# One fused transformer block on eight cores: a new fixed order of the stages on every engine

## The chip, the cores and the metric

The kernel runs on the eight cores of one Trainium2 chip. Each core computes two of the sixteen sequences of the batch by itself. The metric is the device time of the slowest core, in microseconds (us), as the median of several runs.

## The reference

What has to be computed, for x of 16 x 1024 x 256 and a conditioning vector c (16 x 256):

```
mod = (silu(c) @ wmod) -> sa, ca, ga, sb, cb, gb      (ga, gb kept away from zero)
h = layernorm(x) * (1 + ca) + sa
x = x + ga * (causal attention of h, 16 heads of width 16, then @ w_proj + b_proj)
h = layernorm(x) * (1 + cb) + sb
gate, up = fp4(h) @ fp4(w_gate).T, fp4(h) @ fp4(w_up).T      (inner width 704)
x = x + gb * (fp4(silu(gate) * up) @ fp4(w_down).T)
```

The attention's softmax runs over up to 1024 keys. fp4(...) rounds blocks of 16 values to the eight sizes of a 4-bit format, with one scale for each block, and goes back to fp32.

## The kernel before

Each core has two sequences, b = 0 and 1. **Attention** goes over segments of 512 queries (`sg` 0 and 1 of sequence 0, 2 of sequence 1); the last 512 queries are two segments of 256 (`sg` 3 and 4). In a segment there are four groups `g` of four heads, and in a group the key blocks `kb` of 128 keys up to the diagonal. One key block is a step. TensorE (pe) makes its scores in one or two units (line 1748, the stage `scores`, letter s), ScalarE (act) takes the exponential of each unit (line 1239), GpSimd (pool) cuts the triangle in blocks on the diagonal (line 1061), and TensorE multiplies by the values (line 1768, stage `values`, letter v), summing into the one PSUM bank psY. At a group's end ScalarE copies psY out (line 1246, `y_out`, y), SyncE moves the rows into place with five DMAs (lines 965 and 966), VectorE (dve) takes reciprocals of the sums (line 1445, `y_recip`, y), SyncE moves those too (line 973, `y_recip`, e), and for each two groups VectorE scales them (lines 1458 and 1461, `y_norm`, n). Two rings matter: psS holds two score units, so a unit waits for the exponential two units back (line 1744); prob holds two steps, so an exponential waits for the values two steps back (line 1237). A values stage waits for its exponentials and masks (lines 1762 and 1763).

**The rest** runs between the attention's stages. For the second norm, 256 tokens at a time (a pair): `proj` (p), `ln2_stats`, `ln2` (l; VectorE's part is line 1482), `x_quant`, `x_round`, `x_dequant`, and the transpose `xq_T` (line 1789). For the feed-forward, 128 tokens at a time (a tile t): `gate` (g) and `up` (u) twice each (products at line 1705; ScalarE's tanh at 1273, VectorE's 1522 and 1533), `h_scale`, `h_abs`, `h_round`, `h_dequant` (line 1116), two transposes `hq_T` (h, line 1818) and `down` (d). Products at line 1705 use one of three PSUM banks of psW in turn; a bank is free again when VectorE has read it. At the start the three feed-forward weights are quantized and transposed (`w_scale`, `w_abs`, `w_round`, `w_T`), among the first groups. The front half of each 512 tokens is `ln1`, `h_T` (T), `qk` (q) and `v` (V), with the copies of q and k into place by `stack` (SyncE, line 947).

**What sets the order.** Every engine runs its own list of stages, in order, and waits on semaphores inside them. The lists are the strings of `ORDER` (lines 55 to 79), one letter for one stage of that name; `Order.run` (line 100) takes, for each letter, the next stage of that name, and asserts that the lists can be walked to the end. `every_stage` (line 657) issues them. So nothing but these strings says which stage stands ahead of which on an engine. On SyncE, which has waits of its own (a load of gates or norms into `rows`, line 903, waits until VectorE has done with the old ones, lines 907 and 912), everything behind a waiting stage waits as well.

**Two passes.** The exponentials are taken without the row maximum. A check at the end (letters c, e, f; `check` and `flag`, which stores one number to DRAM) says whether all sums were in range. If not, every engine runs its list a second time with `row_max` (letter r) put in: TensorE makes the scores once more, and VectorE, ScalarE and SyncE find and place the maximum. In the first pass the letter r issues nothing: `row_max` is put among the stages of the second pass only. Its place in the strings is checked all the same, by the dependencies in `attention(sg)`:

```
ready = add('pe', b, 'row_max', (sg, g), add_to + exp_units[-1:])
for e in ('dve', 'act', 'sp'):
    ready = add(e, b, 'row_max', (sg, g), [ready])
```

and the first scores of the group come after SyncE's `row_max`.

Of the kernel before, what the change touches and what calls it, by code (L numbers as in the profile page):

```python
# [53 lines left out]

ORDER = {
    "pe": (
        "TTqqmjVrVossqssvsqTvsrTsvsvVssvsvsvrssqvssvsqsvvrwsswvsVsvsvsvwrsvssqwssvvssqssvsvsTssvwTwvwsvwr"
        "ssvVsVssvqsqvswvsswsvsswwvsvsrssvpvspssvsvqsvssqTssvxsvssgvuTrgusvvsgssugvsvssuVssvsvsxsvssvhhrv"
        "ssgvsqssvdVvhshvrusqvsdgsspvssvuvrgsuvsspssqvvgsursvshqvssxvsshvgruvvsdssvvssvghsvhvurgssvdvsvss"
        "vuvsgruvssvsvvsxhvsspvhgudgvrvssuvshvsshvvsgugvrvssdsvusvsvxhhvvssgsvpurvvssgudsvvsvsvshhgvvssdu"  # L60
        "hrghsvvudssvvxspsvvsgvvsuhsgurvssvhgsvusvvgssvuvvsdshxhvvgudguhhgupgudhxhgcugudhhgugudhhdhhd"),
    "act": (
        "pnTTqqnVrVsvsqssvvsqvsrTTbysssssbsrssyssqbsqVsrwsswybssVsnsbrwsvssqyssvbssqswsssTswsTswrwwbvsyss"
        "vVsVbqssqwsssssswwwssrnvsyssslssqsxsssqsXsTsgslgrTssyxgsssasgsVsssssXssrahssyhvsgvqssVhsrvhqsssy"
        "sgssrlgsassysqvsgvsrxshsqyssXshsraglsysssshgsxhryvsssgsavssrgsyssasXhsshglgrsysshsahsgsrgysxssss"
        "XhhassgsrsgsylssashshgsxsrhhgsyssXasssgslhgsrssyhagsxsgsssshXayhgghhaglgxhXhgaghhagghhahh"),
    "dve": (
        "amiTTaqqMrOqqrcTTWcarWcyqWrqycwwWcrWcwqqWwcwynTyrTwwwWcWqaqwnwrywptpwlxFXyqtqQgrulTgxuTsgXuognus"
        "QrhohgyqdrhuhyqndpgtursgoulpqxrgXyuythqQsrhogyludxnghruhXsygdnroyugusohQphtgdurlgushohgryxudXgus"
        "QhnhgoyruptgusldohhxgydyurXhhgusnQodptgulygurhsxhoggunXuysdhQhogudyguhhnspteogluxguXDdhQshfgougu"  # L70
        "sdhhogugusdhhoHdhhdR"),
    "pool": (
        "nantssssssssssssssssssnssssssssssssssssssssssnsssssssssssesesslssdssxsssslssssdsssxsoshsssssssss"
        "osshssrsessrsssslsesossshssdxssssssloshsssrsdsxsssrsosshsessoshsslsssrossshdrxssssesossslhosrsss"
        "shsssrdxseosshlsssrssdossshsxssssrohreolhrohrohrr"),
    "sp": (
        "ooLsssrssrsosyrsysrwsysrSesysesasersoensylsrlsdysesrelsysrsyresestylsrysaryrseneysreseytslryryre"
        "yetleryrdteleyreyetylettft"),
}


class Order:
# [11 lines left out]
    def add(self, engine, b, name, unit, after=(), bank_until=None):  # L94
        key = (engine, b, name) + unit
        self.stages[key] = (list(after), bank_until)
        self.queues[engine].setdefault(name, []).append(key)
        return key
# [31 lines left out]
def make_plan(B, T, C, FF):  # L130
# [184 lines left out]
    def attention(sg):  # L315
        b, q, many = SEGMENTS[sg]
        hf = q // HALF
        for g in range(NG):
            add_to = know(*(('sp', b, 'stack', g, ten, h) for ten in range(2) for h in range(hf + 1)))
            ready = add('pe', b, 'row_max', (sg, g), add_to + exp_units[-1:])  # L320
            for e in ('dve', 'act', 'sp'):
                ready = add(e, b, 'row_max', (sg, g), [ready])
            for kb in range(last_block(sg) + 1):
                first, w = queries(sg, kb)
# [108 lines left out]
    for b in range(B):  # L433
        for hf in range(NH):
            front(b, hf)
            stacks_of(b, hf)
            if b + hf == 0:
                weights_prepared()
            for sg, (b_, q, many) in enumerate(SEGMENTS):
                if (b_, q // HALF) == (b, hf):  # L440
                    attention(sg)
                    for p in range(q // (2 * P), (q + many) // (2 * P)):
                        pair(b, p)
                        tile(b, 2 * p)
                        tile(b, 2 * p + 1)
# [1449 lines left out]
```

How the kernel before makes its waits and increments, by code:

```python
        def at_least(eng, s, value):  # L628
            if value > 0:
                eng.wait_ge(s, value)
# [231 lines left out]
            def load_x(n, hf):  # L863
                if n:
                    sp.wait_ge(v_spread, v_spread_at(n - 1, NG - 1, hf) + 1)
                tiles = slice(hf * HT, (hf + 1) * HT)
                sp.dma_start(x_norm[:, tiles, :], x[n % B, hf * HALF:(hf + 1) * HALF, :].rearrange(
                    "(t p) c -> p t c", p=P)).then_inc(x_loaded[hf], 16)
# [18 lines left out]
            def load_down(n):  # L888
                sp.wait_ge(attn_lo, 2 * CC)
                sp.dma_start(raw_down[:, :, 0:FF], w_down.rearrange("(k p) n -> p k n", p=P)).then_inc(
                    loaded["wdown"], 16)
# [1 line left out]
            def store_rows(n):  # L894
                sp.wait_ge(rows_made, ROWS_OPS)
                sp.dma_start(mod_dram, row_mods).then_inc(mod_stored, 16)
                sp.wait_ge(mod_stored, 16)
# [32 lines left out]
            def stack(n, g, ten, hf):  # L930
                u = g // 2
                wait_bank(sp, read, n, ("qk", u, ten, hf))
                if ten == 0 and n * NH + hf:
                    ago = n * NH + hf - 1
                    last = last_segment(ago // NH % B, ago % NH)
                    sp.wait_ge(scored, units_to(step_of(ago // NH, last, g, last_block(last)) + 1))
                if ten == 1 and n:
                    last = last_segment((n - 1) % B)
                    sp.wait_ge(scored, units_to(step_of(n - 1, last, g, last_block(last)) + 1))
```

## Time and profile before

| what | value |
|---|---|
| median of 3 runs | 402.19 us (401.48 to 402.24) |
| the profiled execution's own time | 402.23 us |
| its span, slowest core (7) | 400.2 us |
| spans of the eight cores | 394.4 to 400.2 us |
| TensorE busy, share of the span | 346.1 us, 86% |
| VectorE busy | 280.3 us, 70% |
| ScalarE busy | 253.5 us, 63% |
| GpSimd busy | 205.5 us, 51% |
| DMA, share of 16 engines | 27.4% in SyncE's queue |

The span runs from the first to the last instruction of a core; the time is that of the slowest core with some 2 us around it. In the rows, PE is TensorE, PEld its weight loads, ACT ScalarE, DVE VectorE, POOL GpSimd, SP SyncE and SPq its DMA issues. Busy shares are averages over stretches with different limits.

### The profile page before, as it was taken

Reading aid. Unit: us, or ns where it says so; the run is one execution under the profiler, and the core shown is the slowest. Engines: PE = TensorE matmul, PEld = TensorE weight load, DVE = VectorE, ACT = ScalarE, POOL = GpSimd, SP = SyncE. Lnnn points to the kernel's source line nnn. Section 1 sums busy time; section 2 is a strip of 40 time slices with the busy share of each in tenths; the row PEclk is TensorE's granted clock in tenths of the full one; section 3 lists DMA queues with packets and bytes.
Section 4 is the critical chain, followed back from the end, with each engine's and each line's share of the span. In section 5 each row is a group of like instructions: output and inputs, shape, how many; then the busy total and the mean of one; then the engine's idle time right before and its main releaser. Section 6 shows DMA issues by size and latency. Waiting matters only on the chain. (4 is left out here: it accounts for less than half of the span.)

```text
span 400.2 us, 7852 instructions; the slowest of 8 cores (394.4 to 400.2 us)
## 1 busy us (share of the span) xinstructions
PE 346.1 (86%) x2611; PEld 229.3 (57%) x2611; DVE 280.3 (70%) x554; ACT 253.5 (63%) x390; POOL 205.5 (51%) x322
## 2 busy tenths in 40 slices
PE   0599779889999999899998999999999999668851
PEld 0588334444534465466655665776776667557741
DVE  5542484758875868534886887879898897898970
ACT  1633857899988988864766777587566674223220
POOL 8340353603135426683797659466576648442610
PEclk9986977999999999999999999999999999959996
DMA  7944441645435240332232333001002001100001
GB/s 191 296 94 88 90 137 30 163 85 144 111 68 155 42 106 16 68 68 71 78 81 57 80 71 80 4 11 57 9 3 67 8 9 35 30 0 27 2 28 34
DMA packets 27573, 27.95 MB, mean 70 GB/s; under 512 B 8678, under 2 KB 19588, under 8 KB 27524
## 3 DMA queue, kind: packets, MB, share of 16 engines
q1 hardware_dynamic: 27524, 27.36, 27.4%
q8 instruction: 23, 0.38, 0.4%
q14 instruction: 26, 0.21, 0.2%
HBM read 10.30 MB, written 2.11 MB: 31 GB/s over the span
## 5 line engine op out<-in xcount | busy, mean ns | idle before, releaser
L1239 ACT ACTIVATE prob<-psS 128x1024 f32<-128x1024 f32 (+2 forms) x160 | 146.2, 942 | 37.2 <-PE psS L1748 29.5
L1061 POOL TENSOR_SCALAR_AFFINE_SELECT prob<-prob 128x128 f32<-128x128 f32 (+1 forms) x176 | 69.0, 419 | 71.1 <-ACT prob L1239 70.4
L1768 PE MATMUL psY<-prob,v_ones 128*17 128x256 f32 (+1 forms) x960 | 83.7, 433 | 10.0 <-POOL prob L1061 8.2
L1705 PE MATMUL psW<-wgu,xqT 128*128 128x352 f32 x384 | 75.5, 340 | 10.0 <-DVE tanh_g L1522 6.3
L1705 PEld LDWEIGHTS psW<-wgu,xqT 128*128 128x128 f32 x384 | 62.1, 192 | 21.4 <-issue 9.3
L1748 PE MATMUL psS<-qst,kst 64*128 64x256 f32 (+1 forms) x480 | 69.2, 365 | 2.3 <-ACT prob L1239 1.0
L1748 PEld LDWEIGHTS psS<-qst,kst 64*128 64x128 f32 x480 | 37.3, 187 | 51.3 <-issue 28.2
L1705 PE MATMUL psW<-wdown,hqT 128*128 128x256 f32 x272 | 38.3, 297 | 3.9 <-DVE hqT L1555 2.2
L1705 PEld LDWEIGHTS psW<-wdown,hqT 128*128 128x128 f32 x272 | 35.9, 203 | 6.6 <-DVE hqT L1551 4.1
L1768 PEld LDWEIGHTS psY<-prob,v_ones 128*17 128x17 f32 x960 | 17.3, 96 | 38.5 <-POOL prob L1061 13.7
L1705 PE MATMUL psW<-hT,wqkv 128*128 128x512 f32 x96 | 29.1, 444 | 2.8 <-DVE hT L1431 2.8
L814 DVE SCALAR_TENSOR_TENSOR arena<-arena,by_blocks 128x704 f32<-128x704 f32 (+1 forms) x30 | 29.9, 995 | 1.0
L1118 POOL TENSOR_TENSOR arena<-arena,h_scales 128x64 f32<-128x64 f32 (+1 forms) x30 | 28.0, 933 | 2.3
L1282 ACT ACTIVATE hqT<-psW 128x384 fp32r<-128x384 f32 x32 | 15.1, 490 | 18.0 <-PE psW L1818 17.9
L824 DVE SCALAR_TENSOR_TENSOR arena<-step,arena 128x704 f32<-128x704 bf16 (+1 forms) x22 | 21.3, 968 | 6.3 <-ACT step L819 6.2
L1273 ACT ACTIVATE tanh_g<-psW 128x352 f32<-128x352 f32 x32 | 14.9, 465 | 16.9 <-PE psW L1705 16.8
L1116 POOL TENSOR_TENSOR arena<-arena,h_step 128x704 f32<-128x704 f32 x15 | 23.0, 1531 | 5.0 <-DVE arena L824 4.3
L1105 POOL TENSOR_SCALAR h_step<-step 128x704 bf16<-128x704 bf16 x15 | 15.6, 1041 | 18.8 <-ACT step L819 17.9
L1705 PEld LDWEIGHTS psW<-hT,wqkv 128*128 128x128 f32 x96 | 18.7, 208 | 11.3 <-issue 7.3
L809 DVE TENSOR_REDUCE by_blocks<-arena 128x44 f32<-128x704 f32 (+1 forms) x30 | 23.6, 786 | 1.6
L1551 DVE TENSOR_TENSOR hqT<-psW,hqT 128x384 fp32r<-128x384 f32 (+1 forms) x32 | 15.2, 485 | 11.8 <-ACT hqT L1282 11.8
L803 POOL TENSOR_TENSOR x_res<-x_res,dn_gated 128x256 f32<-128x256 f32 x15 | 11.8, 786 | 19.5 <-DVE dn_gated L1563 19.4
(143 smaller groups left out, 496.5 us busy)
## 6 DMA issues: line engine op xcount, KB each, us to landing
kst<-parts_k SPq DMA_DIRECT2D x48, 128.0 KB, 2.5
qst<-parts_q SPq DMA_DIRECT2D x48, 128.0 KB, 2.5
x_norm<-x SPq DMA_DIRECT2D x4, 512.0 KB, 4.2
x_res<-x SPq DMA_DIRECT2D x8, 256.0 KB, 2.9
out<-x_res SPq DMA_DIRECT2D x8, 256.0 KB, 2.2
y_all<-y_raw SPq DMA_DIRECT2D x48, 32.0 KB
prob<-w_mod SPq DMA_DIRECT2D x1, 1024.0 KB, 11.7
rows<-mod_dram SPq DMA_DIRECT2D x4, 256.0 KB, 4.0
```

Of the source, the lines that this page charges most:

```text
L809: chain.add(nc.vector.tensor_reduce(amax, by_block(values), AX_X, ALU.max, apply_absolute_value=True)).done()
L814: chain.add(nc.vector.scalar_tensor_tensor(out=by_block(values), in0=by_block(values), scalar=1.0 / BELOW, in1=over_block(inv), op0=ALU.mu ...
L824: chain.add(nc.vector.scalar_tensor_tensor(out=values, in0=sizes, scalar=TO_STEP, in1=values, op0=ALU.max, op1=ALU.add))
L1061: ins = nc.gpsimd.affine_select(out=tile, in_=tile, compare_op=ALU.is_ge, fill=0.0, base=0, pattern=[[0, places], [1, P]], channel_multipl ...
L1105: nc.gpsimd.tensor_scalar(h_step[:, :], step[:, :], MOST_STEP, TO_STEP, ALU.min, ALU.max).then_inc(h_stepped, 1)
L1116: done.add(nc.gpsimd.tensor_tensor(values, values, h_step[:, :], ALU.subtract)).done()
L1118: done.add(nc.gpsimd.tensor_tensor(by_block(dst), by_block(src), over_block(scale), ALU.mult))
L1239: nc.scalar.activation(weights(n, sg, g, kb, r), score_banks(n, sg, g, kb, r), ACT.Exp, scale=D ** -0.5).then_inc(exped, 1)
L1551: last = nc.vector.tensor_tensor(hqT[1][:, chunks, :], whole[:, 0:chunks.stop - chunks.start, :], hqT[0][:, chunks, :].bitcast(F32), ALU.s ...
L1705: last = nc.tensor.matmul(out_ap, *((a, w) if weight_moves else (w, a)), start=(i == 0), stop=(i == len(todo) - 1))
L1748: last = nc.tensor.matmul(score_banks(n, sg, g, kb, r)[:, t, i * w:(i + 1) * w], kst[rows_of, g, m, kb * P:(kb + 1) * P], qst[rows_of, g, ...
L1768: last = nc.tensor.matmul(psY[j * M:j * M + D + 1, off:off + w], v_ones[:, kb, g * GH + j, :], weights(n, sg, g, kb, r)[:, t, i * w:(i + 1 ...
```

## The change

The five strings are replaced by others with the same letters, each as often as before. No stage is added or taken out, and no instruction, wait or size inside a stage is changed. In `attention`, the order of the three dependencies of `row_max` becomes ScalarE, VectorE, SyncE.

```diff
--- before.py
+++ after.py
@@ -54,28 +54,28 @@
 
 ORDER = {
     "pe": (
-        "TTqqmjVrVossqssvsqTvsrTsvsvVssvsvsvrssqvssvsqsvvrwsswvsVsvsvsvwrsvssqwssvvssqssvsvsTssvwTwvwsvwr"
-        "ssvVsVssvqsqvswvsswsvsswwvsvsrssvpvspssvsvqsvssqTssvxsvssgvuTrgusvvsgssugvsvssuVssvsvsxsvssvhhrv"
-        "ssgvsqssvdVvhshvrusqvsdgsspvssvuvrgsuvsspssqvvgsursvshqvssxvsshvgruvvsdssvvssvghsvhvurgssvdvsvss"
-        "vuvsgruvssvsvvsxhvsspvhgudgvrvssuvshvsshvvsgugvrvssdsvusvsvxhhvvssgsvpurvvssgudsvvsvsvshhgvvssdu"
-        "hrghsvvudssvvxspsvvsgvvsuhsgurvssvhgsvusvvgssvuvvsdshxhvvgudguhhgupgudhxhgcugudhhgugudhhdhhd"),
+        "TTqqmrjVVossqsvsqsvsrTsTvsvsVsvssvrsvsvqssvssqvvwrswsvsVssvvwsvrsswvsqssvvssqssvswTsvsTvswsvrwvs"
+        "VwsvsVsqsvvwssqsvssvswwwssvsvvrsspsvpsvsqsvsvssqsvssTxssvvTgurssvvgsugssuvvssVssgvvssusxsvsvhhrs"
+        "svgqvssdvVhusvshqrvsvsgdpssuvssvguvvrssgspvssuqsvvrsshqvsshxsvsvrgsvvsdsvvuvsgssvhrhusvgvssdvsvv"
+        "ssvurgvvssuxsshhvvpvvssgurgvvssudssvvhhsgvvsurssvvdgssvuvvhsvxsshvvsrgpvvssugussvvdvssvhhssvvgdu"
+        "ghhvvrssusvvsxdpvvsgssvuhsgvvrsuhsvgsuvvsgssvvusvvsdhxvvhgudguhhgpugudhxhgugudhhgugudhhcdhhd"),
     "act": (
-        "pnTTqqnVrVsvsqssvvsqvsrTTbysssssbsrssyssqbsqVsrwsswybssVsnsbrwsvssqyssvbssqswsssTswsTswrwwbvsyss"
-        "vVsVbqssqwsssssswwwssrnvsyssslssqsxsssqsXsTsgslgrTssyxgsssasgsVsssssXssrahssyhvsgvqssVhsrvhqsssy"
-        "sgssrlgsassysqvsgvsrxshsqyssXshsraglsysssshgsxhryvsssgsavssrgsyssasXhsshglgrsysshsahsgsrgysxssss"
-        "XhhassgsrsgsylssashshgsxsrhhgsyssXasssgslhgsrssyhagsxsgsssshXayhgghhaglgxhXhgaghhagghhahh"),
+        "pnTTqqnVVvvrssqsvsvqssrTTsysbssssbrssyssqsbVqswrswsysVbssnsvrwsbssysqswssbsqssTwsssTwswvbrsvsVys"
+        "swvqbsVsswsqssvsswsswrwnsyssslssqsxsssqssXTslsTrgsyvgssgxssssaVsgvssssssXrhahsssygsqVhsshvvqrvsy"
+        "sgsssslrgassvysgxssqsrshsqsysXsshgarsylsssgshsrhxsgysvassssrgssXyhshssasggrlyssshshssagrxssygssh"
+        "sXsssarhgyssgsslasshhgssxghryhssssXassgshlsrgsyshasgsgxssssahXyhgghhgalgxhXhgaghhagghhahh"),
     "dve": (
-        "amiTTaqqMrOqqrcTTWcarWcyqWrqycwwWcrWcwqqWwcwynTyrTwwwWcWqaqwnwrywptpwlxFXyqtqQgrulTgxuTsgXuognus"
-        "QrhohgyqdrhuhyqndpgtursgoulpqxrgXyuythqQsrhogyludxnghruhXsygdnroyugusohQphtgdurlgushohgryxudXgus"
-        "QhnhgoyruptgusldohhxgydyurXhhgusnQodptgulygurhsxhoggunXuysdhQhogudyguhhnspteogluxguXDdhQshfgougu"
-        "sdhhogugusdhhoHdhhdR"),
+        "aimTTqqarMOqqrcTTaWcWrcqrWqycwywrWcwWcyqwWqnTwcrTwywWcwqWawqnrwwwptlxXpFyqtqQrTlguxgTuyXsgougusn"
+        "rQhyohgdqhyunrhqdgptursylguoxgXpuqtryhsqQhrodgrluxgnyhuhsyrXdgonuguQshhptgurolgydushxrhoguXydgus"
+        "QhnorhypgtyuguslodhhxgdunrgXhyuhsQodpytgruhlgushoxgugXuysndhQohguydguhhnspteogulxguXDhdQshgougus"
+        "dhhogugusdhhoHdhhfdR"),
     "pool": (
-        "nantssssssssssssssssssnssssssssssssssssssssssnsssssssssssesesslssdssxsssslssssdsssxsoshsssssssss"
-        "osshssrsessrsssslsesossshssdxssssssloshsssrsdsxsssrsosshsessoshsslsssrossshdrxssssesossslhosrsss"
-        "shsssrdxseosshlsssrssdossshsxssssrohreolhrohrohrr"),
+        "nantsssssssssssssssssssssnssssssssssssssssssnssssssssssssesseslesssdssxssssslssdsssxssosshssssss"
+        "sssohsrsssrsssslssessohsssdsxsssslssoshssssrsdxsssosrsssshsessslohsrssssssossdhsrxsessssosslhors"
+        "sshrsssssdxesohlssssrsossshssdxssroherolhrohrohrr"),
     "sp": (
-        "ooLsssrssrsosyrsysrwsysrSesysesasersoensylsrlsdysesrelsysrsyresestylsrysaryrseneysreseytslryryre"
-        "yetleryrdteleyreyetylettft"),
+        "ooLssrsssrossyrsrysesyssrwSeysssrasoeyselrlslnsysdreeyrssssyeersstrylsrsyesyesrnysrrseyetalyeryr"
+        "tleryeyetdlryeryeetylettft"),
 }
 
 
@@ -318,7 +318,7 @@
         for g in range(NG):
             add_to = know(*(('sp', b, 'stack', g, ten, h) for ten in range(2) for h in range(hf + 1)))
             ready = add('pe', b, 'row_max', (sg, g), add_to + exp_units[-1:])
-            for e in ('dve', 'act', 'sp'):
+            for e in ('act', 'dve', 'sp'):
                 ready = add(e, b, 'row_max', (sg, g), [ready])
             for kb in range(last_block(sg) + 1):
                 first, w = queries(sg, kb)
```

Read as stages, with (sequence; segment, group, key block, unit), the places that the prediction speaks of are:

- TensorE, first groups. Before: `h_T(cc 1)`, `scores(0,1,0,0)`, `values(0,0,2)`, `scores(0,1,0,1)`, `values(0,0,3)`, `v(2)`, `scores(0,1,1,0)`, `scores(0,1,1,1)`. After: `scores(0,1,0,0)`, `h_T(cc 1)`, `values(0,0,2)`, `scores(0,1,0,1)`, `values(0,0,3)`, `scores(0,1,1,0)`, `v(2)`, `scores(0,1,1,1)`.
- TensorE, from group 1 to 2. Before: `scores(0,1,2,0)`, `values(0,1,1)`, `scores(0,1,3,0)`, `values(0,1,2)`, `scores(0,2,0,0)`, `scores(0,2,0,1)`, `qk`, `values(0,1,3)`. After: `scores(0,1,2,0)`, `scores(0,1,3,0)`, `values(0,1,1)`, `scores(0,2,0,0)`, `values(0,1,2)`, `scores(0,2,0,1)`, `values(0,1,3)`, `qk`.
- ScalarE there. Before: `w_abs(0)`, `y_out`, `scores(0,1,0,0)`, `scores(0,1,0,1)`. After: `scores(0,1,0,0)`, `y_out`, `scores(0,1,0,1)`, `w_abs(0)`.
- SyncE, sequence 1. Before: `load_gates(1)`, ..., `y_recip(segment 2, group 0)`, `load_norms(1)`, `y_recip(segment 2, group 1)`, `y_out(segment 2, group 3)`. After: `y_recip(group 0)`, ..., `y_recip(group 1)`, `stack`, `load_norms(1)`, `y_out(group 3)`; `load_gates(1)` stands 13 stages later, behind `store(0,1)`.
- The last pair. TensorE before: `gate(5,0)`, `up(5,0)`, `proj(3)`, `gate(5,1)`, `up(5,1)`, `down(3)`; after: `gate(5,0)`, `proj(3)`, `up(5,0)`, and the same from there. VectorE before: `gate(5,0)`, `ln2(3)`, `up(5,0)`; after: `gate(5,0)`, `up(5,0)`, `ln2(3)`.
- `check` on TensorE and `flag` on VectorE stand behind `hq_T(6,1)` and `hq_T(7,1)`, 13 and 23 stages later.

## Rows read from the trace of the kernel before

**Rows 1.** The page: span, and busy time of each engine (first part)
```profile
span 400.2 us, 7852 instructions; the slowest of 8 cores (394.4 to 400.2 us)
PE 346.1 (86%) x2611; PEld 229.3 (57%) x2611; DVE 280.3 (70%) x554; ACT 253.5 (63%) x390; POOL 205.5 (51%) x322
```

**Rows 2.** Spans of the cores, with mean granted TensorE clock
```profile
core 3: 394.4 us, clock 0.964
...
core 5: 399.6 us, clock 0.953
...
core 7: 400.2 us, clock 0.952
```

**Rows 3.** Busy time by stretch, core 7: stretch, length, engines, clock, DMA share, GB/s
```profile
60.00:141.00 81.00, 75.86 (x518) 36.51 (x516) 55.84 (x113) 73.00 (x109) 30.10 (x68) 0.97 0.40 99
141.00:336.00 195.00, 188.75 (x1633) 126.23 (x1630) 148.74 (x276) 137.28 (x208) 126.35 (x186) 1.00 0.20 48
336.00:393.00 57.00, 40.94 (x242) 36.80 (x241) 46.40 (x90) 14.00 (x28) 22.94 (x25) 0.88 0.07 22
```

**Rows 4.** Timeline of core 7, 49 to 61 us: start, length, instructions, [idle before, releaser]
```profile
49.46 0.61 ACT L819 ACTIVATE step<-arena 128x512 bf16<-128x512 f32 x1
...
57.10 0.59 ACT L1239 ACTIVATE prob<-psS 128x512 f32<-128x512 f32 x1
...
58.47 1.06 PE L1768 MATMUL psY<-prob,v_ones 128*17 128x256 f32 x8 [1.75 <-POOL prob L1061]
...
59.45 1.22 PE L1748 MATMUL psS<-qst,kst 64*128 64x512 f32 x4
...
60.35 1.94 ACT L1239 ACTIVATE prob<-psS 128x1024 f32<-128x1024 f32 x2 [2.66 <-PE psS L1748]
```

**Rows 5.** Timeline of TensorE, core 7, 318 to 324 us
```profile
318.76 0.74 PE L1748 MATMUL psS<-qst,kst 64*128 64x256 f32 x8
...
321.25 0.50 PE L1748 MATMUL psS<-qst,kst 64*128 64x256 f32 x4
321.68 0.63 PE L1768 MATMUL psY<-prob,v_ones 128*17 128x256 f32 x8
322.24 1.23 PE L1705 MATMUL psW<-wgu,xqT 128*128 128x352 f32 x6
...
323.83 1.06 PE L1768 MATMUL psY<-prob,v_ones 128*17 128x256 f32 x16
```

**Rows 6.** Timeline of core 5, 219 to 231 us: SyncE, VectorE, TensorE
```profile
219.91 0.37 SPq L903 DMA_DIRECT2D rows<-mod_dram  x1
220.38 0.56 SPq L973 DMA_DIRECT2D recip_row<-y_recip  x1
...
225.56 0.01 DVE L1458 LOAD_MASK_SELECT recip_row<-recip_row  x1 [2.58 <-DMA y_sums<-y_raw]
...
227.81 3.18 PE L1705 MATMUL psW<-wgu,xqT 128*128 128x352 f32 x12 [2.80 <-DVE tanh_g L1522]
```

**Rows 7.** Timeline of TensorE, core 7, at the same work
```profile
228.20 2.15 PE L1705 MATMUL psW<-wgu,xqT 128*128 128x352 f32 x12 [0.29 <-DVE tanh_g L1522]
```

**Rows 8.** Busy time by stretch: core 5 behind that wait, then core 7 early
```profile
228.00:231.00 3.00, 3.00 (x14) 2.62 (x13) 1.75 (x5) 0.00 (x0) 0.00 (x0) 0.60 0.62 127
...
56.00:72.00 16.00, 13.29 (x89) 6.24 (x82) 9.99 (x24) 10.02 (x16) 8.66 (x18) 0.79 0.27 53
```

**Rows 9.** Timeline of core 7, 355 to 362 us, in the last pair
```profile
355.49 0.52 DVE L1533 TENSOR_TENSOR arena<-tanh_g,psW 128x352 f32<-128x352 f32 x1
...
356.16 2.10 PE L1705 MATMUL psW<-wgu,xqT 128*128 128x352 f32 x6 [0.90 <-DVE arena L1533]
358.06 3.83 PE L1705 MATMUL psW<-wdown,hqT 128*128 128x256 f32 x17
```

**Rows 10.** Waits of TensorE over the whole span, core 7: us, times, longest
```profile
PE psY L1768 <- POOL prob L1061: 8.2, 12, 1.7
```

## The prediction

> **What bounds the kernel now.** I read the page's totals first, then the cores, then busy time by stretch, and last the timeline at single places. TensorE is busy for 86% of the span and no other engine for more than 70% [rows 1], but the stretches differ [rows 3]. From 60 to 141 us ScalarE is busy for 73.0 of 81 us, and ScalarE, with the exponentials, is the bound. From 141 to 336 us TensorE is busy for 188.75 of 195 us: there the end moves by what TensorE's stages take, and waiting leaves at most 6.2 us to win. From 336 us on only feed-forward tiles are left, VectorE is busy for 46.4 of 57 us, and the chain goes back and forth between it and TensorE. The eight cores do the same work and still differ by 5.8 us, from 394.4 to 400.2 [rows 2]; the time is the slowest core's. So each term has to be asked on core 7, and on core 5 beside it, which is only 0.6 us shorter. The profiled execution took 402.23 us, 2.0 more than its span and 0.04 more than the median of 402.19, so a sum against it may stand for the median.
>
> **What the change does.** The letters r issue nothing in the first pass, so no wait is taken out of anything that runs. Whatever the time does comes from stages that changed places. Most moved by one or two places; I take the places where a stage passes one of another kind.
>
> **1. From group 1 to group 2.** Before, ScalarE ends the exponential of `scores(0,1,3,0)` at 57.69, and TensorE stands at `values(0,1,2)`, which waits for its mask until 58.47. Only behind it come the scores of group 2, at 59.45, and their exponential starts at 60.35, after ScalarE has been idle for 2.66 us [rows 4]. After, these scores stand ahead of that values stage. The exponential still waits for it (the ring of two steps), so it can start at about 58.47 + 1.06 = 59.53: 0.8 us sooner. Some 10 us earlier `w_abs` (0.61 us at 49.46, [rows 4]) went behind the first exponentials of group 1, and `scores(0,1,1,0)` went ahead of `v(2)`; I walked the stages from there, and count 0.7 us more, as `v(2)` now delays `scores(0,1,1,1)` in return. Together **-1.5 us**; bounds 0 (the mask decides anyway) and -2.7 (the whole idle time).
>
> **2. What stands next to what on TensorE.** A scores stage of 256 queries holds TensorE for 0.43 us (321.25 to 321.68), but two of them end to end take 0.74 where one takes 0.50: the second adds 0.24, so 0.19 less. A values stage adds 0.56 alone (321.68 to 322.24), and a second behind it 1.06 - 0.63 = 0.43, so 0.13 less [rows 5]. I counted neighbours in both lists between the end of segment 1's group 2 and the last values. Scores behind scores: 28 before, 32 after. Values behind values: 18 before, 28 after. Large products next to each other: 25 in both. That is 4 x 0.19 + 10 x 0.13 = 2.1 us less work in the stretch in which TensorE is the bound: **-2.1 us**; bounds 0 and -2.1.
>
> That stretch's weight loads are busy for 126.2 of 195 us, 65%, against 97% for the matmuls [rows 3]. The Trainium skill (Perfetto Trace Analysis, Identifying the Most-Contended Engine) says that a matmul's busy share does not tell how near TensorE is to its limit, and that the share of weight loads should be asked instead. By that rule TensorE has room there, this term is worth nothing, and the sum below would be 400.6.
>
> **3. The scaling of segment 2.** Before, SyncE stands at `load_norms(1)` until VectorE has finished `ln2(3)`; the reciprocals' move is issued behind it. On core 5 the load goes out at 219.91, the move at 220.38, and VectorE's shuffle starts only at 225.56 after 2.58 us idle; TensorE then waits 2.80 us, and the twelve products behind the wait take 3.18 us [rows 6], where core 7 waited 0.29 and took 2.15 [rows 7]. The granted clock is 0.60 between 228 and 231 us on core 5, that is the lower level of 1.2 GHz for most of it [rows 8]. After, the move stands ahead of the load, behind nothing that waits for `ln2`. Core 5 should win 2.8 + 1.0 = 3.8 us; core 7 wins its 0.29: **-0.3 us** in the sum. The moved `load_gates(1)` now shares SyncE with `store(0,1)` and `load_res`; what waits for it, `res_bias(1,0)`, has some microseconds of room by the order on GpSimd. I cost it at nothing, and that the room is gone is among the waits of term 5.
>
> **4. The last pair.** Before, `up(5,1)` on TensorE waited 0.90 us for VectorE's `up(5,0)` at 355.49, which stood behind `ln2(3)`, and `down(3)` ended at 361.9 [rows 9]. After, VectorE does `up(5,0)` first, so `up(5,1)` follows `gate(5,1)` at once and `down(3)` ends about 0.9 us sooner. VectorE, whose own work here is the same, had waited 0.9 for it but then finds the transposes: **-0.5 us**, bounds 0 and -0.9. The flag's instruction leaves the chain and goes to where VectorE waits for the last `down` products. If that cover were gone, its store to DRAM would cost at most the 5.2 us that the small move of [rows 6] took from 220.38 to 225.56.
>
> **5. New waits.** Ten more values stages follow another directly, and each asks for its exponential and mask sooner. TensorE waited 12 times for masks before, 8.2 us in all, 0.7 each [rows 10]. I count one more such wait: **+0.7 us**; bounds 0 and +3.4, five of them.
>
> The sum on core 7: 402.23 - 1.5 - 2.1 - 0.3 - 0.5 + 0.7 = **398.5 us**. Core 5 ends lower by the 3.5 us more of term 3, so core 7's sum counts.
>
> **The rivals.**
>
> (a) *The forecast*, 398.5, by itself 395.5 to 400.8: chance 0.50.
>
> (b) *Core 7's early loss goes as well.* Its granted clock was 0.79 over 56 to 72 us [rows 8], which is 6.7 us at the lower level, behind two waits of 1.7 us each (one is in [rows 4]). Work of 6.7 us at half speed is 3.4 us at full speed. After, the waits there are spread and shorter. If the clock does not fall, core 7 gives 398.5 - 3.4 = 395.1. Against it: the waits there get shorter by some tenths only, and one of them stays at a microsecond and more. Chance 0.10.
>
> (c) *The savings on TensorE come back as waits*, as the rule of the skill under term 2 has it: the exponentials and masks decide when a values stage may start, and packing two together only makes the second wait. For it: TensorE's waits before are at masks and exponentials. Then 398.5 + 2.1 = 400.6, with 399.6 to 402.8 around it. That the change does not do what it says is here too: with no wait removed from the first pass, an order found anew may be as good as the old one. Chance 0.20, about half of it faster.
>
> (d) *Slower, by the clock.* The place is any new wait of TensorE of some 2 us or more, as at 225 us on core 5: most likely where `v(2)` or a packed pair of values waits. Its price is that of [rows 6 to 8]: 2.2 to 2.8 us of waiting and 1.0 of half speed, some 3.4 us. One on the slowest core gives 401.9, and two give 405.3; from the second on the change is slower. For it: three places before have such waits, and the list was changed everywhere. Against it: term 3 takes one of the three away. The Trainium skill (TensorE: Matmul & The Clock Gate, A second HAM failure mode) tells of frequent short idle times that throw the clock between its two levels. By that rule the early groups, with many short waits, are where it would strike. Chance 0.20, nearly all of it slower, around 404.5.
>
> **How the numbers follow.** The predicted time is that of (a). A measurement of this kernel can tell some 0.2%, 0.8 us, from no change: faster is below 401.4, slower above 403.0. Faster: 0.50 + 0.10 + 0.10 from (c) = 0.70. The same: 0.07 from (c) and 0.03 from (d) = 0.10. Slower: 0.20. The range goes from 394.5, below (b), to 403.5, which takes in (c) and leaves out most of (d) and the sum of all upper bounds.
>
> **What would show it right or wrong.** Right, step by step: the first exponential of group 2 starts within 0.2 us of the end of `values(0,1,2)`; from the first gate to the last values TensorE's stages take some 2 us less, with no more waiting than 6 to 7 us; no core has its clock at the lower level between 200 and 250 us, and core 5 ends at least 4 us sooner; `up(5,1)` follows `gate(5,1)` without a gap. Wrong: a wait of TensorE over 2 us that was not there, with a lower clock behind it; or 141 to 336 us as long as before with more and shorter waits, which is (c).

## The result, and the profile after

The changed kernel takes 396.63, 398.50 and 395.34 us where the one before took 401.06 to 402.24 (median 401.84). The ratio is 0.989, with a 95% interval of 0.985 to 0.994: 4.3 us less. (A fourth execution, 426.7 us with the clock of one die at 0.81, is left out of the ratio.) The profiled execution took 396.63 us. The page's totals and the cores, which answer to [rows 1, 2]:

```profile
span 394.8 us, 7847 instructions; the slowest of 8 cores (388.7 to 394.8 us)
PE 340.7 (86%) x2611; PEld 228.8 (58%) x2611; DVE 280.4 (71%) x554; ACT 254.5 (64%) x390; POOL 205.3 (52%) x322
```

```profile
core 1: 394.8 us, clock 0.957
...
core 3: 388.7 us, clock 0.972
...
core 7: 390.5 us, clock 0.964
```

On the slowest core TensorE is busy for 5.4 us less, the others about as long as before. The slowest core is another one now, and TensorE's busy time is also longer where its clock is lower; core 3, whose clock is full from 137 us to the last pair in both, shows below what the order itself saves. The mean span of the cores went from 397.2 to 392.1 us.

The forecast was a sum on core 7, and that core does not bear it out. Its span fell by 9.7 us, from 400.2 to 390.5, where the sum had 3.7. By the stretches defined below, 4.3 us of it lie in S1, 1.1 in S2, 3.7 in S4 and 0.2 in S5, S6 is 1.9 longer, and the last product and the last store took 2.5 less. The time is set by core 1 now, which went from 399.2 to 394.8.

**Where it went.** The two TensorE lists have places at which both have done the same stages, only in another order. Between two such places the work is the same, so the times can be compared. I cut the run at seven of them and took each stretch's length from the TensorE timelines of all eight cores (mean, us; the stage named is the old list's at the stretch's start):

```
stretch                                     before   after
S1 first transpose to gate(0,0)              122.2   121.6
S2 gate(0,0) to gate(2,0)                     26.8    25.7
S3 gate(2,0) to scores(2,3,0,0)               37.5    37.5
S4 scores(2,3,0,0) to scores(3,2,2,0)         38.9    34.0
S5 scores(3,2,2,0) to up(2,1), sequence 1     74.1    73.9
S6 up(2,1) to down(7), sequence 1             72.6    73.2
```

Nearly the whole gain lies in S2 and S4. The four stretches S2 to S5 on core 3, whose clock is full there in both, as busy time by stretch (columns as in [rows 3]), before and then after:

```profile
137.07:163.87 26.80, 25.75 (x192) 14.99 (x190) 18.52 (x32) 22.43 (x34) 14.11 (x26) 1.00 0.25 60
163.87:201.29 37.42, 37.41 (x268) 24.53 (x266) 22.68 (x43) 24.65 (x40) 24.22 (x47) 1.00 0.35 79
201.29:239.24 37.95, 34.48 (x322) 22.05 (x322) 29.70 (x59) 26.68 (x41) 26.43 (x42) 1.00 0.34 80
239.24:313.29 74.05, 72.99 (x677) 52.60 (x677) 60.37 (x113) 50.23 (x75) 49.70 (x59) 1.00 0.09 23
```

```profile
135.85:161.56 25.71, 25.71 (x195) 15.07 (x187) 18.67 (x33) 22.65 (x34) 14.10 (x24) 1.00 0.24 50
161.56:199.04 37.48, 36.12 (x266) 24.43 (x267) 24.95 (x50) 24.59 (x40) 24.31 (x48) 1.00 0.36 82
199.04:233.09 34.05, 33.89 (x324) 22.33 (x321) 23.12 (x48) 26.79 (x40) 25.04 (x40) 1.00 0.37 81
233.09:307.03 73.94, 72.07 (x677) 52.23 (x679) 61.86 (x119) 50.05 (x75) 48.24 (x58) 1.00 0.11 26
```

Read length minus PE busy as waiting. Over the four, the length fell by 5.0 us (176.2 to 171.2): PE busy by 2.8 (170.6 to 167.8) and waiting by 2.2 (5.6 to 3.4). The two do not add up in every stretch. In S3 there is 1.3 us less work and 1.35 us more waiting, and in S5 0.9 us less work and 0.8 us more waiting: 2.2 of the 2.8 us of saved work came back as waits. Only in S4 is less work (0.6 us) also less time. All eight cores agree: on average TensorE's busy time fell by 1.3 us in S3 and 0.9 in S5, and its waiting rose by 1.3 and 0.7. So the length fell almost wholly by waits that went, 1.05 us in S2 and 3.3 in S4. The longest new wait, in S3, on core 3 after:

```profile
196.83 0.44 PE L1748 MATMUL psS<-qst,kst 64*128 64x128 f32 x4
198.32 1.35 PE L1768 MATMUL psY<-prob,v_ones 128*17 128x384 f32 x16 [1.05 <-POOL prob L1061]
```

and on GpSimd, which has no pause over 0.15 us from 191.9 to 199.0 (dequantization of h, tile 2, then six masks in one row):

```profile
191.93 0.77 POOL L1105 TENSOR_SCALAR h_step<-step 128x704 bf16<-128x704 bf16 x1
192.85 1.79 POOL L1116 TENSOR_TENSOR arena<-arena,h_step 128x704 f32<-128x704 f32 x1
194.72 2.10 POOL L1118 TENSOR_TENSOR arena<-arena,h_scales 128x64 f32<-128x64 f32 x2
196.76 2.22 POOL L1061 TENSOR_SCALAR_AFFINE_SELECT prob<-prob 128x128 f32<-128x128 f32 x6
```

**The signs the prediction named.** On core 7 after, `values(0,1,2)` ends at 56.84 and ScalarE starts group 2's first exponential at 56.90, where before it started at 60.35 [rows 4]:

```profile
56.21 0.63 PE L1768 MATMUL psY<-prob,v_ones 128*17 128x256 f32 x8 [0.72 <-POOL prob L1061]
```

```profile
56.90 1.94 ACT L1239 ACTIVATE prob<-psS 128x1024 f32<-128x1024 f32 x2 [0.35 <-PE psY L1768]
```

Between 219 and 223 us, where core 5 now scales segment 2, the granted clock is full; [rows 8] had 0.60. No core has its clock at the lower level between 200 and 250 us, and core 5 ends 7.9 us sooner (399.6 to 391.7). In the last pair `gate(5,1)` and `up(5,1)` are one row of twelve products, without the 0.90 us of [rows 9], but behind a wait of 5.0 us (5.96 before) and at half the clock:

```profile
346.55 3.86 PE L1705 MATMUL psW<-wgu,xqT 128*128 128x352 f32 x12 [5.00 <-DVE tanh_g L1522]
```

And the waits of TensorE on core 7, over the whole span, for [rows 10]:

```profile
PE psY L1768 <- POOL prob L1061: 7.7, 9, 1.9
```

Two waits have grown to 2 us: 1.95 us ahead of `values(0,3,1)` at 72.5, where it was 1.23, and 1.97 us ahead of `up(3,1)` at 320.5, where there was none. Behind the first, six cores show the clock at 1.2 GHz for 3.4 us or, on cores 4 and 6, for 10.2; behind the second, five cores for 3.4 to 6.8 us.

### The profile page after: what moved, and what is told of

Read it like the earlier page. It is cut to its first block and busy times, and to the rows that moved or that the text cites. A ratio compares the mean times of both kernels' runs of the same rounds, so it can differ in the third digit from the quotient of the medians.

```text
span 394.8 us, 7847 instructions; the slowest of 8 cores (388.7 to 394.8 us)
## 1 busy us (share of the span) xinstructions
PE 340.7 (86%) x2611; PEld 228.8 (58%) x2611; DVE 280.4 (71%) x554; ACT 254.5 (64%) x390; POOL 205.3 (52%) x322
## 5 line engine op out<-in xcount | busy, mean ns | idle before, releaser
L1061 POOL TENSOR_SCALAR_AFFINE_SELECT prob<-prob 128x128 f32<-128x128 f32 (+1 forms) x176 | 68.1, 415 | 63.5 <-ACT prob L1239 63.3
L1768 PE MATMUL psY<-prob,v_ones 128*17 128x256 f32 (+1 forms) x960 | 82.2, 435 | 8.2 <-POOL prob L1061 7.7
L1748 PE MATMUL psS<-qst,kst 64*128 64x256 f32 (+1 forms) x480 | 68.0, 363 | 2.5 <-ACT prob L1239 1.7
L1748 PEld LDWEIGHTS psS<-qst,kst 64*128 64x128 f32 x480 | 37.4, 187 | 48.9 <-issue 30.2
L1768 PEld LDWEIGHTS psY<-prob,v_ones 128*17 128x17 f32 x960 | 18.3, 96 | 38.6 <-POOL prob L1061 15.2
L1705 PE MATMUL psW<-hT,wqkv 128*128 128x512 f32 x96 | 28.0, 432 | 2.8 <-DVE hT L1431 2.8
L824 DVE SCALAR_TENSOR_TENSOR arena<-step,arena 128x704 f32<-128x704 bf16 (+1 forms) x22 | 20.3, 922 | 7.3 <-ACT step L819 6.9
L1533 DVE TENSOR_TENSOR arena<-tanh_g,psW 128x352 f32<-128x352 f32 x32 | 16.5, 515 | 9.4 <-PE psW L1705 8.3
```

Source lines behind the costliest of these rows:

```text
L824: chain.add(nc.vector.scalar_tensor_tensor(out=values, in0=sizes, scalar=TO_STEP, in1=values, op0=ALU.max, op1=ALU.add))
L1061: ins = nc.gpsimd.affine_select(out=tile, in_=tile, compare_op=ALU.is_ge, fill=0.0, base=0, pattern=[[0, places], [1, P]], channel_multipl ...
L1533: nc.vector.tensor_tensor(hid[:, t % 2, GU_FIRST[s]:GU_FIRST[s] + GUW], tanh_g[:, k % 2, :], bank(n, "up", t, s)[:, 0:GUW], ALU.mult).then ...
L1705: last = nc.tensor.matmul(out_ap, *((a, w) if weight_moves else (w, a)), start=(i == 0), stop=(i == len(todo) - 1))
L1748: last = nc.tensor.matmul(score_banks(n, sg, g, kb, r)[:, t, i * w:(i + 1) * w], kst[rows_of, g, m, kb * P:(kb + 1) * P], qst[rows_of, g, ...
L1768: last = nc.tensor.matmul(psY[j * M:j * M + D + 1, off:off + w], v_ones[:, kb, g * GH + j, :], weights(n, sg, g, kb, r)[:, t, i * w:(i + 1 ...
```

## The experiments

Where a ratio is given it is to the kernel before, run beside it on the same chip, with its 95% interval. Only the lists of stages differ. S1 to S6 are the stretches above.

**1 to 4. One stretch of the new lists at a time.** Each takes the new lists for one part of the run, on all five engines, and the old ones elsewhere.

```diff
-every list old
+e1_head: new to 128 us, then old
+e2_mid1: old, new from 128 to 238 us, old
+e3_mid2: old, new from 238 to 313 us, old
+e4_tail: old to 313 us, then new
```

> The new lists up to the middle of segment 1's group 2 (scores(1,2,3,0) on TensorE, some 128 us), the old ones behind. Theory A (the prediction's terms): term 1 keeps its 1.5 us to the end, so every core's scores(0,3,0,0) starts 1.5 to 2 us sooner than before and the time is 400.5 or so. Theory B (what the trace of after shows on core 3: 2.3 us sooner at scores(0,2,0,0), 1.3 at scores(1,2,0,0), 0.1 at gate(0,0)): the gain of the first groups is given back by 137 us, because ScalarE's work sets the end of that stretch; mean core span within 0.7 us of before's 397.2 and no change in the time.

> The new lists only between some 128 and 238 us (to scores(3,2,2,0)), the old ones on both sides. Theory A (terms 2 and 3): about half of the neighbours' 2.1 us and the reciprocals' move, mean core span 1 to 2 us shorter, core 5's 4 us shorter, no clock loss at 228 us. Theory B (trace of after: 6 to 7 us sooner on core 3 between gate(0,0) and scores(3,1,..)): mean core span 5 us or more shorter than 397.2, time 396 to 397.5; the whole gain of the change lies here and is more than neighbours and the one move can give.

> The new lists only between some 238 and 313 us. Theory A: the other half of the neighbours' saving, mean core span 0.5 to 1 us shorter. Theory B (trace of after: core 3 gives back some 2 us between 254 and 291 us): this quarter of the lists is worse than the old one, mean core span 1 to 2.5 us longer than 397.2. If it is no longer, what was given back there had been lent by the quarter ahead of it (stages that had run early and then waited).

> The new lists only behind some 313 us. Theory A (terms 4 and 2): up(5,1) follows gate(5,1) without a gap and the end is 0.5 to 1 us sooner. Theory B: the late flag makes the last store land in 2.7 to 3.3 us where it took 2.2 on most cores, and a wait of 2 us ahead of up(3,1) takes the rest: no change, mean core span within 0.5 us of 397.2. On core 7, whose last store took 4.3 us before, the end is 1 us sooner all the same.

```
kernel     ratio to before (95%)       S1     S2    S3    S4    S5    S6
before     1                          122.2  26.8  37.5  38.9  74.1  72.6
after      0.989 (0.985 to 0.994)     121.6  25.7  37.5  34.0  73.9  73.2
e1_head    1.002 (1.000 to 1.005)     122.8  26.8  37.5  39.0  74.1  72.2
e2_mid1    0.991 (0.988 to 0.994)     121.4  25.7  37.5  34.1  74.9  72.5
e3_mid2    1.000 (0.999 to 1.002)     122.2  26.8  37.5  37.5  74.5  72.5
e4_tail    1.006 (1.004 to 1.009)     121.9  26.8  37.6  38.0  74.2  73.3
```

The stretches are nearly independent: each new piece gives S2, S3 and S4 as the whole change does, or as before. (S4 outside e2 differs between runs, 37.5 to 39.0, by how many cores have the wait of [rows 6].) S1 and S6 vary by 1 to 2 us between kernels that have the same lists there, with the clock of the early groups and of the last tiles. Theory B holds for the head: `scores(0,3,0,0)` comes sooner, by 3 us in after (68.5 to 65.4, medians of the cores), by 1.2 in e1_head (67.3), and by 2.0 on core 3 of after, whose clock losses up to there are those of before; at `gate(0,0)` that is gone. It holds for the middle: all of the gain is in 128 to 238 us, far more than terms 2 and 3 put there. For 238 to 313 us the time is neutral, but the saving that theory A counts on is there and comes to nothing: in S5 TensorE's busy time is 0.6 us less than before (72.95 to 72.32, means of the cores) and its waiting 1.0 us more (1.10 to 2.14). On e3's core 3, to be read beside the 74.05 and 72.99 above:

```profile
240.15:314.75 74.60, 72.35 (x681) 52.11 (x677) 60.34 (x116) 51.27 (x77) 49.42 (x61) 1.00 0.09 25
```

And the new tail is worse than the old: on e4's slowest core, which has the wait of [rows 6] as well, the wait ahead of `up(3,1)` was 2.58 us, and the clock behind it is 0.66:

```profile
331.70 0.63 PE L1705 MATMUL psW<-wgu,xqT 128*128 128x352 f32 x1 [2.58 <-DVE tanh_g L1522]
```

```profile
330.00:340.00 10.00, 8.30 (x54) 6.25 (x54) 7.37 (x15) 4.93 (x7) 4.92 (x8) 0.66 0.01 1
```

**5. The move on SyncE alone.**

```diff
 SyncE, kernel before, sequence 1
+y_recip(segment 2, group 1)
 load_norms(1)
-y_recip(segment 2, group 1)
```

> The kernel before with one edit: on SyncE the move of the reciprocals of segment 2's group 1 stands ahead of the load of the norms' parameters (term 3 alone). Theory A (term 3): up(4,1) no longer waits 2 to 3 us on any core, no core's clock falls at 226 to 229 us, the stretch from scores(2,3,0,0) to scores(3,2,2,0) (38.9 us on average over the cores before, 40.8 to 41.3 on three of them, 37.3 to 37.9 on the other five) is 37.3 to 37.9 on all; time 0.3 to 0.6% less where the slowest core was one of the three. Theory B: the wait comes from VectorE's own order (y_norm ahead of gate), not from SyncE; two to four cores still have 40.8 or so, and the time is the same.

0.993 (0.991 to 0.996), 2.7 us for one stage moved by one place: theory A. S4 is 37.0 to 37.3 us on all eight cores. Core 5, where [rows 6] had the wait of 2.80 us and products of 3.18, shows no wait and 2.19:

```profile
224.89 0.63 PE L1768 MATMUL psY<-prob,v_ones 128*17 128x256 f32 x8
225.45 2.19 PE L1705 MATMUL psW<-wgu,xqT 128*128 128x352 f32 x12
```

**6. The new wait at 72 us.**

```diff
 GpSimd, kernel after
 mask of scores(0,3,1,0)
-ln1_stats(0), sequence 1
 mask of scores(0,3,1,1)
+ln1_stats(0), sequence 1
```

> The kernel after with one edit: on GpSimd ln1_stats(0) of sequence 1 goes behind the masks of scores(0,3,1,1). Theory A (rival d of the prediction came true in a small way: this stage holds the masks up, TensorE waits 2 us ahead of values(0,3,1), and the clock falls behind it for 3.4 us on four cores and for 10.2 on two): no clock loss at 72 to 74 us, scores(1,0,0,1) starts 1.5 to 3 us sooner, mean core span 1 to 3 us shorter than after's 392.1 and a time 0.3 to 0.7% below after's (394 to 395.5). Theory B: ScalarE, busy for nine tenths of the time from 60 to 141 us, sets the end of that stretch: what is won at 74 us is gone by gate(0,0) at 138, and the time is after's.

0.989 (0.986 to 0.991), as after, and theory A falls at once: the wait is still 1.95 us, and seven cores lose the clock at 72 to 78 us. So theory B, what a removed wait would be worth, was not tested. GpSimd now waits itself, for ScalarE's exponential, which stands behind `v(3)` and `w_abs(3)`:

```profile
71.11 1.47 POOL L1061 TENSOR_SCALAR_AFFINE_SELECT prob<-prob 128x128 f32<-128x128 f32 x2 [1.32 <-ACT prob L1239]
...
72.64 1.48 PE L1768 MATMUL psY<-prob,v_ones 128*17 128x384 f32 x8 [1.95 <-POOL prob L1061]
```

**7. The late flag.**

```diff
 TensorE and VectorE, kernel after
+check, flag behind gate(6,0) and hq_T(4,1), as before
-check, flag behind hq_T(6,1) and hq_T(7,1)
```

> The kernel after with check on TensorE and flag on VectorE back in their early places. Theory A (the late store of the flag slows the last store of the output): from the end of TensorE's last product to the end of the span 6.0 to 6.4 us on most cores, where after has 6.7 to 7.5 on all; mean core span 0.8 us shorter than after's, time 0 to 0.2% less. Theory B (the late flag costs nothing; the landing differs by chance): 6.7 to 7.5 us as after.

Theory A for the landing: from the end of TensorE's last product to the end of the span 6.1 to 6.5 us on all cores, against 6.7 to 7.5 in after. The time does not show it: 0.990 (0.987 to 0.992), and 0.8 us is 0.2%, less than the interval. With the early flag single cores take 7.3 to 8.2 us in other kernels (one in before, five in e8_old_tail), so an early flag does not free every core of it; why, is open.

**8. The old tail.**

```diff
-kernel after: new lists to the end
+new lists to up(2,1) of sequence 1 (some 307 us), then the old ones
```

> The new lists up to up(2,1) (some 307 us), the old tail behind (which has the early flag too). Theory A (stretches add up, as the four kernels with one stretch each have it): the stretch behind 307 us takes 72.6 us as before, not 73.2; with the 0.8 us of the flag mean core span 1.4 us shorter than after's 392.1, no clock loss at 322 us on any core, time 0.2 to 0.5% below after's. Theory B (the new tail is fitted to the new middle, and the old one is not): new waits at the seam, and no gain or a loss against after.

0.987 (0.984 to 0.989). S6 is 71.5 us where after has 73.2, and no core loses the clock at 322 us. The pieces fit at the seam: theory A. S6 is even 1.1 us shorter than in before with the same lists; seven cores of before have the lower level for 3.4 us near 370 us, and no core of e8_old_tail does. The ratio's interval overlaps after's; the stretch decides.

**9. Two edits on top of it.**

```diff
 GpSimd
+mask of scores(2,2,1,0)
 h_dequant(2)
-mask of scores(2,2,1,0)
 VectorE, last pair
 gate(5,0)
+up(5,0)
 ln2(3)
-up(5,0)
```

> The kernel with the new lists up to 307 us and the old tail (e8_old_tail), with two edits in stretches that the profile keeps apart. (1) On GpSimd the mask of scores(2,2,1,0) goes ahead of h_dequant(2). Theory A (the work that neighbours on TensorE save between gate(2,0) and scores(2,2,3,0), 37.5 to 36.1 us, came back as waits for masks, 1.0 us of it at values(2,2,1)): the wait is 0.5 us or less and the stretch takes 37.0 us. Theory B (something else holds this stretch at 37.5 us): the wait moves, and it is 37.5. (2) On VectorE up(5,0) goes ahead of ln2(3), which is term 4 alone. Theory A (term 4): up(5,1) follows gate(5,1) without its 0.9 us and the stretch behind up(5,0) takes 0.5 us less than the 44.8 of e8_old_tail. Theory B: ln2(3) and all behind it on VectorE come 0.5 us later, VectorE is the bound there, and the stretch is as long. In the time neither can be told from e8_old_tail's; the stretches decide.

0.984 (0.980 to 0.988), the lowest ratio of all. The first edit did nothing: S3 is 37.5 us on every core and the wait 1.07. GpSimd did the same work in another order: `h_dequant(2)` started 0.8 us later, behind the mask, and the mask of `scores(2,2,1,1)` came no sooner. From 194.6 to 201.6 us GpSimd has no pause over 0.1 us on core 0; it is the bound there, so theory B. The second edit, term 4 alone, took S6 from 71.5 to 71.0, and behind `up(5,0)` from 44.8 to 44.2: theory A. The wait of 0.90 us is gone, and the lower level lasts 6.8 us on every core where e8_old_tail has 10.2; how much of the 0.6 us is the one and how much the other is open.

**10 and 11. GpSimd's list by itself.**

```diff
 e10_old_pool = e2_mid1, but
-GpSimd new between 128 and 238 us
+GpSimd old
 e11_pool_only = e5_sp, but
-GpSimd old
+GpSimd new between 172 and 238 us
```

> The kernel e2_mid1 (new lists between 128 and 238 us) with GpSimd's old list. What of the 3.5 us less waiting between gate(0,0) and scores(3,2,2,0) comes from GpSimd's order? Theory A (it is TensorE's, ScalarE's and VectorE's order; masks are only asked for at another time): the three stretches take 25.7, 37.5 and 34.0 us as in e2_mid1, within 0.4 us. Theory B (GpSimd's order, with masks and the dequantization of the tile for xq_T(2)): 1.5 to 3 us of waits for GpSimd come back, and the time is 0.4% or more above e2_mid1's.

> The kernel e5_sp (before, with the one move on SyncE) with GpSimd's new list between 172 and 238 us, all other lists old. Theory A: GpSimd's order alone does not shorten the stretch from scores(2,3,0,0) to scores(3,2,2,0), which is 37.3 us in e5_sp and 34.0 in after; 37.0 to 37.5, and the time is e5_sp's. Theory B: it takes away the waits for masks and for xq_T(2) there (0.56, 0.48 and 0.54 us in e5_sp), and the stretch takes 35.7 to 36.2 us; the rest to 34.0 is neighbours on TensorE and ScalarE's order.

```
kernel          ratio to before (95%)      S2     S3     S4    S5
e2_mid1         0.991 (0.988 to 0.994)    25.7   37.5   34.1  74.9
e10_old_pool    1.004 (1.002 to 1.006)    25.7   41.0   35.5  76.2
e5_sp           0.993 (0.991 to 0.996)    26.8   37.5   37.3  74.1
e11_pool_only   1.013 (1.010 to 1.016)    26.8   44.8   36.2  74.8
```

Both theories had a part of it, and neither had S3. In e10, A is right in S2, and in S4 on the four cores whose clock is full there (34.1 us); B is right in the time. In e11, B is right in S4 (36.2), and the kernel is the slowest of the study. In e11, on core 1, the mask of `scores(2,2,0,1)` waits until 196.56 us for its exponential, which stands behind `h_abs(2)` in ScalarE's old list and starts at 195.37, as soon as its scores are there. `h_dequant(2)` (3.6 us), which the new list has ahead of the next masks, starts only at 198.97. TensorE waits 3.54 us for them, and the clock behind it is at the lower level for the whole ten microseconds:

```profile
198.97 1.79 POOL L1116 TENSOR_TENSOR arena<-arena,h_step 128x704 f32<-128x704 f32 x1
200.84 1.75 POOL L1118 TENSOR_TENSOR arena<-arena,h_scales 128x64 f32<-128x64 f32 x2
202.54 2.21 POOL L1061 TENSOR_SCALAR_AFFINE_SELECT prob<-prob 128x128 f32<-128x128 f32 x6
```

```profile
204.08 1.48 PE L1768 MATMUL psY<-prob,v_ones 128*17 128x384 f32 x8 [3.54 <-POOL prob L1061]
```

```profile
204.00:214.00 10.00, 9.92 (x41) 5.95 (x42) 3.50 (x11) 3.23 (x7) 5.05 (x10) 0.51 0.17 29
```

In e10 it is the mirror image: `h_dequant(2)` stands behind the masks of `scores(2,2,1)` and ahead of that of `scores(2,2,2)`, and TensorE's new list has `values(2,2,2)` right behind `values(2,2,1)`: 2.64 us of waiting, and the clock at 1.2 GHz for 6.8 us on four cores:

```profile
205.77 1.05 PE L1768 MATMUL psY<-prob,v_ones 128*17 128x256 f32 x8 [2.64 <-POOL prob L1061]
```

**12. VectorE reads gate(5,0) and up(5,0) earlier still.**

```diff
 VectorE, e8_old_tail
 h_scale(4)
+gate(5,0), up(5,0)
 proj(3), ln2_stats(3), check, h_round(4)
-gate(5,0)
 ln2(3)
-up(5,0)
 ScalarE
+gate(5,0)
 h_abs(4)
-gate(5,0)
```

> The new lists up to 307 us with the old tail (e8_old_tail), and in the last pair gate(5,0) and up(5,0) on VectorE directly behind h_scale(4), ahead of proj(3) (on ScalarE gate(5,0) ahead of h_abs(4)). It goes one step further than term 4, which put up(5,0) ahead of ln2(3) alone and took 44.8 to 44.15 us in the stretch behind up(5,0). Theory A (TensorE's idle time of 6 us ahead of gate(5,1) and the lower clock behind it are what down(3) pays for, 3.0 to 3.8 us where it takes 2.1 at the full clock; VectorE then waits for it): gate(5,1), up(5,1) and down(3) are done before proj(3) is through VectorE, xq_T(3) follows x_dequant(3) at once, and the stretch takes 43.0 to 43.8 us. Theory B (VectorE is the bound all the way, and its work is the same; the idle time only moves behind down(3) and the lower clock with it): 44.0 to 44.8 us. In the time 0 to 0.3% either way from e9_two's ratio of 0.984 to before.

0.988 (0.986 to 0.991). Behind `up(5,0)` 45.5 us, longer than 44.8 and than e9's 44.2: not even theory B's range. TensorE did its twenty-nine products at the full clock, `down(3)` in 2.09 us, and then stood idle for 7.14 us in one piece:

```profile
339.88 2.09 PE L1705 MATMUL psW<-wdown,hqT 128*128 128x256 f32 x17
349.11 0.88 PE L1818 MATMUL psW<-ident,arena 128*128 128x128 f32 x3 [7.14 <-DVE tanh_g L1522]
```

```profile
345.00:359.00 14.00, 7.47 (x27) 6.29 (x28) 12.44 (x24) 3.35 (x6) 3.81 (x4) 0.51 0.06 19
```

The clock is at the lower level for those 14 us, where e8_old_tail has it so for 10.2 and e9 for 6.8, and what is slow now is the transposes and `gate(6,0)`, on which VectorE waits.

## Why the prediction came out as it did

The forecast was 398.5 us; by the ratio the kernel takes 397.5. Case (a) is what happened, by a sum whose terms were partly wrong and cancelled: that the number came out is in good part luck.

**Term 1 (-1.5) failed as a term of the end.** Its mechanism is there: the sign at 56.9 us is met, and group 3 starts 1 to 3 us sooner. But the step assumed that what is won at 58 us is kept. e1_head shows that it is not. The prediction said itself that ScalarE is the bound from 60 to 141 us; the same line of [rows 3] has TensorE busy for longer (75.86 us against 73.00), so which engine takes the gain back is argued and not shown. What the traces show is that TensorE waits longer later: 1.95 us at `values(0,3,1)`, and between `values(1,1,2)` and `gate(0,0)` 2.3 us where it was 0.9. Measured in S1: -0.6 in after, +0.6 in e1, and -0.2 between the averages of the seven kernels with the new head (121.9) and the seven with the old one (122.0), less than they scatter.

**Term 2 (-2.1) held as work and failed as time.** PE busy fell by 2.8 us on core 3 with the clock full. The prediction's count of large products next to each other, 25 in both lists, hid where they are: seven in S3 after against two before, behind another large product or a transpose. Two of them take 2.15 us [rows 7] where one takes 1.23 [rows 5]; by core 3's rows the second costs some 0.2 less, and a transpose behind a large product some 0.15 less. With these and the prediction's two sizes the count, stretch by stretch, gives 2.5 in all, 1.15 of it in S3, where 1.3 was measured. But the step from work to time, "the stretch in which TensorE is the bound", was wrong in S3 and S5, and 2.2 of the 2.8 us came back as waits; what is left for this term is some 0.6 us, in S4. The rule of the Trainium skill (Perfetto Trace Analysis, Identifying the Most-Contended Engine) would have made this term nothing. In S3 and S5 the time came out as by the rule, in S4 it did not; and in S3 of before, with weight loads busy for 24.5 of 37.4 us, TensorE waited for 0.01 us only. What holds S3 at 37.5 us is GpSimd's masks (e9_two); in S5 the new waits are mostly for GpSimd too (1.3 of 1.6 us on core 3), which no run took apart.

**Term 3 (-0.3) was mis-sized, by where it was asked.** The mechanism was right in every part (e5_sp), but I charged it to core 7 of one execution. The time is that of whichever core is slowest in each execution, and three of eight had the wait; it gives 2.7 us alone. A cost that strikes some cores and not others has to be charged to the maximum, not to the core that was slowest once.

**Term 4 (-0.5) held where it stands alone** (e9: 0.65, with a lower level that is 3.4 us shorter), and in after it is buried: S6 is 0.6 us longer than before. The prediction did not see what else came with the new tail: `x_quant(2)` ahead of `gate(3,0)` on VectorE and the wait of 1.97 us ahead of `up(3,1)`, with the clock loss of rival (d) behind it (e4: 0.4 to 0.9% slower), and, outside S6, the late flag, with a landing of 6.7 to 7.5 us where e7_flag has 6.1 to 6.5; the sum had it at nothing.

**Term 5 (+0.7) had the sign wrong.** The waits for masks are 9 and 7.7 us, not 13 and 8.9. What the prediction had no term for is the waits that went: 1.07 us in S2, and in S4 those that e5_sp leaves, 2.9 us down to 0.16. That is the largest part of the gain. It comes with the other four engines' lists, since e10 has it too (no waiting in S2, 0.2 us in S4) with GpSimd's old list; in S4 GpSimd's new list alone takes the waiting from 2.9 to 1.5 us (e11). What GpSimd's new list does for them is in S3, where they wait 4.6 us with the old one (e10) and 1.35 with the new. Which single moves do it was not taken apart further.

**The rivals.** (b) came in part on the core it was written for: core 7's loss of 6.8 us at 58 us is gone, one of 3.4 at 73 us took its place, and S1 is 4.3 us shorter there. It did not set the time: core 1, the slowest after, had no such loss in before, and cores 4 and 6 now lose 10.2 us at 73. (c) came in S3 and S5 for 2.2 us, which is the whole of term 2's forecast; waits that went elsewhere, which no term had, covered it. (d) came twice, each time without deciding; e11 and e10 are what it looks like when it does.

## What to carry to other kernels

Cut two orders of the same work at the places where the bounding engine has done the same set of stages: the stretches between them can be compared to a tenth of a microsecond where the clock is full, while the time as a whole has an interval of 0.4%, and put together anew (old tail, new middle). An order is one object over all engines: GpSimd's list, which the change needs, costs some 2% by itself (e11_pool_only's 1.013 against e5_sp's 0.993), with one stage of 3.6 us ahead of a mask that TensorE waits for. And ask for each gain which engine is the bound behind it, as less work on a busy engine is less time only if no other engine is close behind, and for each wait on how many cores it falls.

## What the hardware showed that I had not expected

**VectorE waits out GpSimd.** Ahead of `up(3,1)`, VectorE's `x_quant(2)` is slow. On core 7 before, with GpSimd idle, and after, beside `h_dequant(2)`:

```profile
322.91 0.18 DVE L811 TENSOR_SCALAR x_scales<-by_blocks 128x32 f32<-128x32 f32 x1
...
323.51 0.69 DVE L814 SCALAR_TENSOR_TENSOR arena<-arena,by_blocks 128x512 f32<-128x512 f32 x1
```

```profile
315.94 1.52 DVE L811 TENSOR_SCALAR x_scales<-by_blocks 128x32 f32<-128x32 f32 x1
...
317.88 1.92 DVE L814 SCALAR_TENSOR_TENSOR arena<-arena,by_blocks 128x512 f32<-128x512 f32 x1
```

```profile
315.89 1.53 POOL L1116 TENSOR_TENSOR arena<-arena,h_step 128x704 f32<-128x704 f32 x1
317.50 1.75 POOL L1118 TENSOR_TENSOR arena<-arena,h_scales 128x64 f32<-128x64 f32 x2
```

The small operation of 0.18 us started 0.05 us behind GpSimd's and ended 0.04 us behind its end. That is 2.6 us more for two instructions. The Trainium skill (SBUF — State Buffer, section SBUF: two separate sides) says that a GpSimd operation and a VectorE operation that works in a two-port mode or has two SBUF inputs take a shared pair of ports by an exclusive lock, for a whole instruction, so that the other is blocked. The first pair of rows agrees with it; which mode VectorE's operations ran in, the rows do not show. No run here separates the two stages, so how much of the 1.97 us it makes is argued only.

**The lower clock lasts 6.8, 10.2 or 13.7 us, by how TensorE's waits lie.** In the last pair TensorE waits 5.96 us ahead of `gate(5,1)` in e8_old_tail and in e9_two alike. In e8_old_tail a wait of 0.90 us follows it, and the clock is at the lower level for 10.2 us on all eight cores; in e9_two that wait is gone (one of 0.79 us comes 7.8 us later, ahead of `xq_T(3)`), and it is 6.8 us on all eight. In e12_tail the idle time from `proj(3)` to `gate(6,0)` is 10.6 us (1.03 + 7.14 + 1.64 + 0.77, core 1), against 7.8 in e9_two (5.96 + 0.79 + 1.09, core 0), and the level is the lower one for 13.7 us on all eight cores, into the tile that follows. [rows 3] showed only the mean of 0.88 over this part.
